# A fused attention and mixture-of-experts kernel: the second and third turns of the first attention stage moved next to score steps, three value products in a row, norm sums in 64-column tiles

## The chip, the cores and the metric

The kernel runs on one core of one Trainium2 chip. The metric is the device time of one execution in microseconds (us), and the time of a kernel is the median over its runs. The core has a matrix engine (TensorE, PE in the profile, with its weight loads as PEld), VectorE (DVE), ScalarE (ACT), GpSimd (POOL), and SyncE (SP), which issues the transfers. Each engine works through its own instructions in order and waits on semaphores for the others.

## The reference

Eight sequences of 512 tokens with 128 features go through four stages, each added to its input after a layer norm: attention a, a mixture of experts, attention b (six layers), the mixture of experts again. The change lies in attention a only:

```python
q, k, v = split(X @ w_qkv, 3);  kk, vk, _, _ = split(X @ w_kvkv, 4)      # 16 heads of 64
SK   = cumsum(outer(kk, vk), over tokens) + sqrt(64) * eye(64)           # a 64 x 64 state per token
norm = sqrt(sum(SK * SK)) + 1e-8
Qn   = einsum('i,ji->j', q, SK / norm)                                   # per token
Qr, Kr = rotary(Qn), rotary(k)
attn = softmax(causal(Qr @ Kr.T / 8))                                    # 512 x 512 per head
out  = (attn @ v) @ w_out + b_out
```

## The kernel before

Attention a takes the heads two at a time (8 pairs) and the sequences one at a time (8), so it has 64 units of work. It is a software pipeline: one pass of the pipeline, called a slot here, makes the inputs (projections, state, keys, query) of one unit and does the softmax part of the unit before it, and the output product of the one before that. The order of the steps in a slot is written out by hand in the class AttentionPlan: SLOT for TensorE, GpSimd and SyncE, ACT for ScalarE and DVE for VectorE. No planner is involved. A sequence of 512 tokens is four tiles of 128 queries, c = 0 to 3. The steps, with their lines:

- P0 to P3 (line 438): projections of X in three passes each. P3 makes k and kk. ScalarE copies them to k_own and kkT (line 650). SyncE then starts two transfers that swap neighbouring rows of k_own into k_swap; on GpSimd P3 is k_sin (line 401), which waits for them, and then keys = k_cos + k_sin (line 405). k_cos is VectorE's (line 702).
- S0 to S3 (lines 571 and 575): scores of tile c against keys 0 to c, into the banks s0 and s1. VectorE takes the row maximum (line 756) and the shift (line 759), ScalarE the exponentials, into prob (line 673).
- T0 to T3 (line 590): the turns, transposes of prob[c % 2] into the banks t0 and t1, which ScalarE copies to probT (line 661). T1 is 8 instructions, T2 12, T3 16.
- W0 to W3 (line 604): value products from probT into the bank z. W0 is 4 instructions, W1 8, W2 12, W3 16. W3 and T3 of a unit lie in the next slot.
- St (lines 506 and 512), Yi, Yj (line 456) and Ys (line 535): state and the query through the state. Ys also gives the vector that VectorE multiplies into zk (line 727) and sums along the tokens into zk_upto (line 730, a scan).
- inc (line 547): the norm sums, small matmuls with a slice of zk_upto as weights and a two-column operand. TensorE waits for the scan ahead of it. VectorE and GpSimd make the square root from it (lines 734 and 409).
- Xn on GpSimd: the next sequence split in two parts, x_hi (line 394) and x_lo (line 397), which the next slot's P0 waits for.
- weights, in the last slot but one of a head pair: VectorE builds w_hi and w_lo for the next pair (lines 688 and 690), ahead of zk and the scan in its order.

The orders, as they stand before:

```python
SLOT = ("P0 T3 S0 P1 W3 inv P2 S1 L outs T0 P3 weights S2 Xn St T1 Yi Yj Ys S3 W0 T2 inc W1 W2").split()
ACT = "P0 T3 S0 P1 P2 inv S1 T0 P3 S2 Ys T1 T2 S3".split()
DVE = "S0 W3 S1 L outs S2 St P3 weights Ys S3 inc rot scale".split()
```

Of the kernel before, what the change touches and what calls it, by code (L numbers as in the profile page):

```python
# [12 lines left out]
ACT = mybir.ActivationFunctionType  # L13
AX = mybir.AxisListType
P = 128
TILES = 4
SEQ = TILES * P
# [192 lines left out]
class AttentionPlan:  # L210
# [1 line left out]

    SLOT = ("P0 T3 S0 P1 W3 inv P2 S1 L outs T0 P3 weights S2 Xn St T1 Yi Yj Ys S3 W0 T2 inc W1 W2").split()
    LEAD = "X P0 P1 P2 L P3 Xn St Yi Yj Ys inc".split()
    ACT = "P0 T3 S0 P1 P2 inv S1 T0 P3 S2 Ys T1 T2 S3".split()
    DVE = "S0 W3 S1 L outs S2 St P3 weights Ys S3 inc rot scale".split()
    FILLS = dict(X="", Xn="", Yi="", Yj="", P0="a0 a1", P1="a2 a0", P2="a1 a2", L="a0 a1", P3="a0 a1", St="a2",
                 Ys="a0 a1", inc="a2", inv="", outs="a2 z", T0="t0 t1", weights="", T1="t0 t1", T2="t0 t1", T3="t0 t1",  # L220
# [13 lines left out]
def attention_block(nc, mem, ins, B):  # L234
# [7 lines left out]
    H, HD, EPS = 16, 64, 1e-8  # L242
# [6 lines left out]
    with ExitStack() as ctx:  # L249
        def sb(name, shape, dt=F32):  # L250
            return ctx.enter_context(nc.sbuf_tensor("a_" + name, shape, dt))
# [29 lines left out]
        row_sum = sb("row_sum", [P, U])  # L281
        inv_sum = sb("inv_sum", [P, U])
        prob = [[sb(f"prob{i}_{h}", [P, SEQ]) for h in range(2)] for i in range(2)]
        probT = [sb(f"probT{i}", [P, 2, SEQ]) for i in range(2)]

        headsT = sb("headsT", [P, SEQ])
        ps = {k: ctx.enter_context(nc.psum_tensor("a_" + k, [P, 512], F32)) for k in ("a2", "t0", "t1", "z")}
# [44 lines left out]
        def rows(h):  # L332
            return slice(h * HD, (h + 1) * HD)

        with nc.Block() as block:
# [79 lines left out]
            def _(pe):  # L415
# [10 lines left out]
                def body(step, slot, sequence):  # L426
# [89 lines left out]
                    elif step == "Yi":  # L516

                        for half in range(2):
                            ready(f"a{half}", "P3")
                        intra(0)  # L520
                    elif step == "Yj":

                        wait(pe, "y_intra", slot, 1)
                        pe.nop(nofuse=True)
                        intra(1)
                    elif step == "Ys":

                        ready("a2", "St")
                        wait(pe, "y_intra", slot, 2)
                        pe.nop(nofuse=True)  # L530
                        for c in range(TILES):
                            for half in range(2):
                                for n in range(2):
                                    for h in range(2):
                                        t = nc.tensor.matmul(yz[side(h, n), n, c, half, :], state[rows(h), c, half, :],
                                                             qv[rows(h), c, n, rows(half)], start=False,
                                                             stop=c == TILES - 1 and half == 1, skip_group_check=True)
                                    if c == TILES - 1 and half == 1:
                                        t.then_inc(filled[f"a{n}"], 1)
                    elif step == "inc":  # L540

                        wait(pe, "zk_sums", slot, 1)
                        free("a2")
                        for c in range(TILES):
                            for r in range(4):
                                at = c * P + 32 * r
                                t = nc.tensor.matmul(ps["a2"][32 * r:32 * (r + 1), 2 * c:2 * c + 2],
                                                     zk_upto[:, at:at + 32], mem["twos_own"][:], start=True, stop=True)
                        t.then_inc(filled["a2"], 1)
                    elif step == "outs":  # L550
                        pe.wait_ge(made_out, slot.layer + 2)
                        banks = ("a2", "z")
                        for bank in banks:
                            free(bank)
                        for c in range(TILES):
                            for h, bank in enumerate(banks):
                                t = nc.tensor.matmul(ps[bank][:, c * P:(c + 1) * P], headsT[rows(h), c * P:(c + 1) * P],
                                                     w_o[rows(h), :], start=True, stop=True)
                                if c == TILES - 1:
                                    t.then_inc(filled[bank], 1)  # L560
                    elif step[0] == "S":
                        c = int(step[1])
                        if c == 0:

                            pe.wait_ge(s["keys"], slot.of("mix") + 2)
                            pe.wait_ge(s["query"], slot.of("mix") + 2)
                        own = slice(c * P, (c + 1) * P)
                        for h in range(2):
                            free(f"s{h}")
                        for h in range(2):  # L570
                            nc.tensor.matmul(ps[f"s{h}"][:, 0:(c + 1) * P], query[slot.parity][rows(1 - h), own],  # L571
                                             keys[slot.parity][rows(1 - h), 0:(c + 1) * P], start=True, stop=False)
                        for half in range(2):
                            for h in range(2):
                                t = nc.tensor.matmul(ps[f"s{h}"][:, c * P + half * HD:(c + 1) * P],  # L575
                                                     mem["ident16"][rows(1 - h), half, :],
                                                     mem["future16"][rows(1 - h), half, half * HD:P],
                                                     start=False, stop=half == 1)
                                if half:
                                    t.then_inc(filled[f"s{h}"], 1)  # L580
                    elif step[0] == "T":
                        c = int(step[1])
                        for bank in ("t0", "t1"):
                            free(bank)
                        for h in range(2):
                            wait_emptied(pe, f"s{h}", slot, f"S{c}") if c < TILES - 1 else wait_free(pe, f"s{h}", slot, "T3")
                            for j in range(c + 1):
                                at = (h * (c + 1) + j) * HD
                                for half in range(2):
                                    t = nc.tensor.transpose(ps[f"t{half}"][:, at:at + HD],  # L590
                                                            prob[c % 2][h][rows(half), j * P:(j + 1) * P],
                                                            mem["ident"][rows(half), rows(half)])
                                    if h == 1 and j == c:
                                        t.then_inc(filled[f"t{half}"], 1)
                    elif step[0] == "W":
                        c = int(step[1])
                        for bank in plan.FILLS[f"T{c}"].split():
                            ready(bank, f"T{c}")
                        if c == 0:
                            free("z")  # L600
                        values = tok[slot.parity if c < TILES - 1 else 1 - slot.parity]
                        for j in range(c + 1):
                            for h in range(2):
                                t = nc.tensor.matmul(ps["z"][rows(h), c * P:(c + 1) * P],  # L604
                                                     values[:, j, P + h * HD:P + (h + 1) * HD],
                                                     probT[c % 2][:, h, j * P:(j + 1) * P],
                                                     start=c == 0 and j == 0, stop=c == TILES - 1 and j == c,
                                                     skip_group_check=True)
                        if c == TILES - 1:
                            t.then_inc(filled["z"], 1)  # L610
# [4 lines left out]
            def _(act):  # L615
# [13 lines left out]
                def body(step, slot, sequence):  # L629
# [27 lines left out]
                    elif step[0] == "T":  # L657
                        c = int(step[1])
                        for half in range(2):
                            full(f"t{half}")  # L660
                            nc.scalar.copy(probT[c % 2][:, :, 0:(c + 1) * P]  # L661
                                           .rearrange("p h (j s n) -> p h j s n", s=2, n=HD)[:, :, :, half, :],
                                           ps[f"t{half}"][:, 0:2 * (c + 1) * HD]
                                           .rearrange("p (h j n) -> p h j n", h=2, n=HD)).then_inc(emptied[f"t{half}"], 1)
# [1420 lines left out]
```

## Time and profile before

| what | value |
|---|---|
| median of 3 runs | 3508.47 us (3507.74 to 3513.45) |
| span of the profiled execution | 3508.2 us |
| attention a, about | 77 to 1393 us of the span |
| TensorE busy in the whole span | 3198.1 us (91%) |
| VectorE, ScalarE, GpSimd busy | 2484.6, 1941.2, 1248.8 us |
| mean granted TensorE clock | 0.973 |

The profiled execution's own time isn't recorded apart from its span. The span of 3508.2 us lies 0.3 us under the median of the runs, so what lies around it is small, and a sum made against the span can be read against the median. A busy share is an average over four stages; what the change is worth is decided in the first of them.

### The profile page before, as it was taken

Reading aid. Unit: us, or ns where it says so; the run is one execution under the profiler, and the core shown is the slowest. Engines: PE = TensorE matmul, PEld = TensorE weight load, DVE = VectorE, ACT = ScalarE, POOL = GpSimd, SP = SyncE. Lnnn points to the kernel's source line nnn. Section 1 sums busy time; section 2 is a strip of 40 time slices with the busy share of each in tenths; the row PEclk is TensorE's granted clock in tenths of the full one; section 3 lists DMA queues with packets and bytes.
Section 4 is the critical chain, followed back from the end, with each engine's and each line's share of the span. In section 5 each row is a group of like instructions: output and inputs, shape, how many; then the busy total and the mean of one; then the engine's idle time right before and its main releaser. Section 6 shows DMA issues by size and latency. Waiting matters only on the chain. (4 is left out here: it accounts for less than half of the span.)

```text
span 3508.2 us, 125238 instructions
## 1 busy us (share of the span) xinstructions
PE 3198.1 (91%) x53104; PEld 2420.4 (69%) x53104; DVE 2484.6 (71%) x6237; ACT 1941.2 (55%) x4014; POOL 1248.8 (36%) x980
## 2 busy tenths in 40 slices
PE   3999999999999998899889999999999999967998
PEld 2777777777777776677666767777776677745776
DVE  4776676677667776777667777777777777757775
ACT  2666666666666665666444555445555554525665
POOL 3333333333333332455513332323323323233554
PEclk9999999999999999999989999999999999988999
DMA  2000000000000000333200000000000000002333
GB/s 94 34 31 27 34 30 31 27 34 30 31 26 34 27 30 20 98 113 109 85 17 3 3 18 3 18 3 3 18 3 18 3 3 3 3 1 83 111 113 107
DMA packets 75861, 129.36 MB, mean 37 GB/s; under 512 B 11312, under 2 KB 21040, under 8 KB 74928
## 3 DMA queue, kind: packets, MB, share of 16 engines
q1 hardware_dynamic: 75312, 121.36, 10.6%
q8 instruction: 428, 7.01, 0.8%
q14 instruction: 121, 0.99, 0.1%
HBM read 85.15 MB, written 2.62 MB: 25 GB/s over the span
## 5 line engine op out<-in xcount | busy, mean ns | idle before, releaser
L673 ACT ACTIVATE a_prob<-a_s,a_shift,a_scale 128x128 f32<-128x128 f32 (+3 forms) x512 | 311.7, 613 | 239.7 <-DVE a_shift L759 228.6
L1783 POOL TENSOR_TENSOR ffn_weighed<-ffn_silu,ffn_shares 128x512 f32<-128x512 f32 x256 | 332.3, 1300 | 266.5 <-ACT ffn_silu L1747 245.7
L756 DVE TENSOR_REDUCE a_neg_max<-a_s 128x2 f32<-128x256 f32 (+3 forms) x256 | 209.2, 817 | 297.7 <-PE a_s L575 297.7
L977 POOL TENSOR_TENSOR t_rstd<-t_var_eps,minus_half 128x4 f32<-128x4 f32 x96 | 97.6, 1017 | 755.1 <-DVE t_var_eps L1352 755.1
L401 POOL TENSOR_TENSOR a_k_sin<-a_k_swap,sin_swap 128x512 f32<-128x512 f32 x64 | 82.8, 1294 | 776.9 <-DMA a_k_swap<-a_k_own 776.9
L1272 ACT COPY t_num<-t_n 128x512 f32<-128x512 f32 x96 | 56.2, 585 | 455.2 <-PE t_n L1059 454.6
L1899 DVE TENSOR_TENSOR ffn_ps_u<-ffn_weighed,ffn_ps_u 128x512 f32<-128x512 f32 x256 | 177.5, 693 | 155.6 <-POOL ffn_weighed L1783 154.2
L1420 DVE TENSOR_TENSOR t_mixed<-t_s,upto 128x512 f32<-128x512 f32 x384 | 238.2, 683 | 14.4 <-PE t_s L1035 12.7
L1747 ACT ACTIVATE ffn_silu<-ffn_ps_g 128x512 f32<-128x512 f32 x272 | 163.3, 600 | 128.8 <-PE ffn_ps_g L1637 112.7
L661 ACT COPY a_probT<-a_t 128x128 f32<-128x128 f32 (+3 forms) x512 | 194.0, 433 | 64.3 <-PE a_t L590 60.9
L1732 ACT CAST ffn_h_hi<-ffn_ps_u 128x512 fp32r<-128x512 f32 x272 | 159.3, 586 | 124.0 <-DVE ffn_ps_u L1899 117.8
L1035 PE MATMUL t_s<-t_phi_q,t_kz 32*128 32x64 f32 x6144 | 205.3, 277 | 20.9 <-issue 20.8
L1035 PEld LDWEIGHTS t_s<-t_phi_q,t_kz 32*128 32x128 f32 x6144 | 191.1, 190 | 31.5 <-issue 27.2
L571 PE MATMUL a_s<-a_keys,a_query 64*128 64x128 f32 (+3 forms) x1024 | 205.0, 477 | 3.7 <-ACT a_prob L673 3.7
L604 PE MATMUL a_z<-a_probT,a_tok 128*64 128x128 f32 x2560 | 189.3, 287 | 2.5 <-ACT a_probT L661 2.5
L1059 PE MATMUL t_n<-t_mixed,t_v_pad 128*32 128x64 f32 x6144 | 184.3, 222 | 6.9 <-DVE t_mixed L1420 5.0
L1875 DVE TENSOR_TENSOR ffn_h_lo<-ffn_ps_u,ffn_h_hi 128x512 fp32r<-128x512 f32 x272 | 186.0, 684 | 0.5 <-ACT ffn_h_hi L1732 0.5
L1195 PE MATMUL t_w<-t_w,t_hid 128*128 128x128 f32 x1536 | 184.2, 278 | 2.1 <-DVE t_hid L1459 2.1
L1195 PEld LDWEIGHTS t_w<-t_w,t_hid 128*128 128x128 f32 x1536 | 175.1, 192 | 7.0 <-issue 3.9
L985 POOL TENSOR_TENSOR t_scaled<-t_xn,t_rows 128x512 f32<-128x512 f32 x96 | 122.2, 1273 | 155.4 <-DVE t_xn L1359 155.4
L1059 PEld LDWEIGHTS t_n<-t_mixed,t_v_pad 128*32 128x32 f32 x6144 | 143.0, 111 | 46.3 <-issue 43.2
L1055 PE MATMUL t_n<-t_phi_q,t_kv 128*32 128x64 f32 x5376 | 159.8, 221 | 0.0
(230 smaller groups left out, 8926.9 us busy)
## 6 DMA issues: line engine op xcount, KB each, us to landing
ffn_shares<-ffn_spread SPq DMA_DIRECT2D x256, 256.0 KB, 3.2
a_k_swap<-a_k_own SPq DMA_DIRECT2D x128, 128.0 KB, 2.1
a_y_swap<-a_y_own SPq DMA_DIRECT2D x128, 128.0 KB, 2.0
a_staged<-in_pairs SPq DMA_DIRECT2D x8, 384.0 KB, 3.1
t_next<-in_t_w SPq DMA_DIRECT2D x12, 256.0 KB, 3.0
t_next_rows<-in_t_rows SPq DMA_DIRECT2D x6, 448.0 KB, 4.1
x<-in_x SPq DMA_DIRECT2D x8, 256.0 KB, 5.0
out<-x SPq DMA_DIRECT2D x1, 2048.0 KB, 8.7
```

The source lines that it names most:

```text
L571: nc.tensor.matmul(ps[f"s{h}"][:, 0:(c + 1) * P], query[slot.parity][rows(1 - h), own], keys[slot.parity][rows(1 - h), 0:(c + 1) * P], sta ...
L604: t = nc.tensor.matmul(ps["z"][rows(h), c * P:(c + 1) * P], values[:, j, P + h * HD:P + (h + 1) * HD], probT[c % 2][:, h, j * P:(j + 1) * ...
L661: nc.scalar.copy(probT[c % 2][:, :, 0:(c + 1) * P] .rearrange("p h (j s n) -> p h j s n", s=2, n=HD)[:, :, :, half, :], ps[f"t{half}"][:, ...
L673: nc.scalar.activation(prob[c % 2][h][:, 0:(c + 1) * P], ps[f"s{h}"][:, 0:(c + 1) * P], ACT.Exp, bias=shift[:, k:k + 1], scale=scale[slot. ...
L756: nc.vector.tensor_reduce(neg_max[:, two], ps_s[:, :, 0:(c + 1) * P], AX.X, ALU.max, negate=True).then_inc(s["negs"], 1)
L1035: mm = nc.tensor.matmul(ps[f"s{r}"][:, u * SPAN:(u + 1) * SPAN], kz[t][strip(r), u, :, :].rearrange("p h n -> p (h n)"), phi_q[parity][t][ ...
L1059: mm = nc.tensor.matmul(ps[bank][strip(r), at], v_pad[:, u, 4 * t + r, :, :].rearrange("p h n -> p (h n)"), mixed[t][r][:, u, :], start=u ...
L1195: t = nc.tensor.matmul(ps["w1"][:, chunk(c)], hid[f][:, chunk(c)], w_2[:, f, :], start=f == 0, stop=f == FT - 1)
L1420: nc.vector.tensor_tensor(mixed[t_][r][:], ps[f"s{r}"][:].rearrange("p (u n) -> p u n", u=SPANS), mem["upto"][:].unsqueeze(1).broadcast_to ...
L1783: nc.gpsimd.tensor_tensor(weighed[n % 2][:], silu[n % 2][:], shares[k % RING][:], ALU.mult).then_inc(weighed_done, 1)
L1875: nc.vector.tensor_tensor(h_lo[n % 3][:], ps_u[n % 3][:], h_hi[n % 3][:].bitcast(F32), ALU.subtract).then_inc(lo_done, 1)
L1899: nc.vector.tensor_tensor(ps_u[n % 3][:], (weighed if i else silu)[n % 2][:], ps_u[n % 3][:], ALU.mult).then_inc(hid_done, 1)
```

## The change

Three things are changed, all in attention a.

1. The order of the steps. T1 moves from behind St to the place ahead of S2. T2 moves from behind W0 to the place right behind S3, and W1 moves ahead of inc. On ScalarE T1's copies move ahead of S2 and Ys. VectorE's order stays.
2. probT gets a third buffer, so that T2's copies don't overwrite what W0 still reads: buffers 0, 1 and 2 hold 4, 2 and 3 tiles, and the index is c % 3 instead of c % 2.
3. inc is made of 8 matmuls with 64 columns of zk_upto as weights instead of 16 with 32.

```diff
-    SLOT = ("P0 T3 S0 P1 W3 inv P2 S1 L outs T0 P3 weights S2 Xn St T1 Yi Yj Ys S3 W0 T2 inc W1 W2").split()
+    SLOT = ("P0 T3 S0 P1 W3 inv P2 S1 L outs T0 P3 weights T1 S2 Xn St Yi Yj Ys S3 T2 W0 W1 inc W2").split()
-    ACT = "P0 T3 S0 P1 P2 inv S1 T0 P3 S2 Ys T1 T2 S3".split()
+    ACT = "P0 T3 S0 P1 P2 inv S1 T0 P3 T1 S2 Ys T2 S3".split()
-        probT = [sb(f"probT{i}", [P, 2, SEQ]) for i in range(2)]
+        probT = [sb(f"probT{i}", [P, 2, (TILES, 2, 3)[i] * P]) for i in range(3)]
                         for c in range(TILES):
-                            for r in range(4):
-                                at = c * P + 32 * r
-                                t = nc.tensor.matmul(ps["a2"][32 * r:32 * (r + 1), 2 * c:2 * c + 2],
-                                                     zk_upto[:, at:at + 32], mem["twos_own"][:], start=True, stop=True)
+                            for half in range(2):
+                                at = c * P + HD * half
+                                t = nc.tensor.matmul(ps["a2"][rows(half), 2 * c:2 * c + 2],
+                                                     zk_upto[:, at:at + HD], mem["twos_own"][:], start=True, stop=True)
-                                                     probT[c % 2][:, h, j * P:(j + 1) * P],
+                                                     probT[c % 3][:, h, j * P:(j + 1) * P],
-                            nc.scalar.copy(probT[c % 2][:, :, 0:(c + 1) * P]
+                            nc.scalar.copy(probT[c % 3][:, :, 0:(c + 1) * P]
```

## Rows read from the trace of the kernel before

**Rows 1.** One build slot: busy us (and count) per engine, granted clock, DMA share, GB/s.

```profile
375.00:388.00 13.00, 10.25 (x130) 7.75 (x123) 9.26 (x15) 5.87 (x13) 5.74 (x4) 0.74 0.06 21
```

**Rows 2.** Waits in attention a: waiter, cause, total us, times, longest.

```profile
PEld a_a L438 <- POOL a_x_lo L397: 4.6, 13, 0.4
PE a_a L547 <- DVE a_zk_upto L730: 39.1, 61, 3.0
```

**Rows 3.** Timeline of TensorE: start, us, work, count, [idle before]; an ordinary slot.

```profile
724.13 0.92 PE L571 MATMUL a_s<-a_keys,a_query 64*128 64x384 f32 x4
...
725.06 0.57 PE L506 MATMUL a_a<-a_tok 128*64 128x64 f32 x12
...
726.17 0.46 PE L590 MATMUL a_t<-ident,a_prob 64*128 64x64 f32 x8
726.56 0.69 PE L456 MATMUL a_a<-a_lin,a_tok 64*64 64x64 f32 x32
...
730.86 0.59 PE L590 MATMUL a_t<-ident,a_prob 64*128 64x64 f32 x12
731.80 0.43 PE L547 MATMUL a_a<-twos_own,a_zk_upto 128*32 128x2 f32 x32 [0.36 <-DVE a_zk_upto L730]
732.17 1.31 PE L604 MATMUL a_z<-a_probT,a_tok 128*64 128x128 f32 x20
733.41 0.50 PE L438 MATMUL a_a<-a_x_hi,a_w_hi 128*128 128x512 f32 x1
...
735.01 0.71 PE L590 MATMUL a_t<-ident,a_prob 64*128 64x64 f32 x16
735.56 0.44 PE L571 MATMUL a_s<-a_keys,a_query 64*128 64x128 f32 x4
...
737.26 1.09 PE L604 MATMUL a_z<-a_probT,a_tok 128*64 128x128 f32 x16
...
744.26 0.92 PE L571 MATMUL a_s<-a_keys,a_query 64*128 64x384 f32 x4
```

**Rows 4.** Timeline of VectorE, the same slot.

```profile
727.44 1.27 DVE L702 TENSOR_TENSOR a_k_cos<-a_k_own,cos 128x512 f32<-128x512 f32 x1
...
730.29 1.45 DVE L730 TENSOR_TENSOR_SCAN a_zk_upto<-ones,a_zk 128x512 f32<-128x512 f32 x1
```

**Rows 5.** Timeline of GpSimd, the same slot.

```profile
726.89 1.27 POOL L401 TENSOR_TENSOR a_k_sin<-a_k_swap,sin_swap 128x512 f32<-128x512 f32 x1 [11.79 <-DMA a_k_swap<-a_k_own]
728.84 1.27 POOL L405 TENSOR_TENSOR a_keys<-a_k_cos,a_k_sin 128x512 f32<-128x512 f32 x1 [0.68 <-DVE a_k_cos L702]
730.06 0.60 POOL L394 CAST a_x_hi<-xT 128x512 fp32r<-128x512 f32 x1
730.81 2.00 POOL L397 TENSOR_TENSOR a_x_lo<-xT,a_x_hi 128x512 fp32r<-128x512 f32 x1
```

**Rows 6.** Timeline of ScalarE: copies of T3, second exponential of S1.

```profile
735.75 1.07 ACT L661 COPY a_probT<-a_t 128x512 f32<-128x512 f32 x2
...
742.10 0.56 ACT L673 ACTIVATE a_prob<-a_s,a_shift,a_scale 128x256 f32<-128x256 f32 x1
```

**Rows 7.** Timeline of GpSimd in a slot whose keys came late.

```profile
334.74 1.27 POOL L405 TENSOR_TENSOR a_keys<-a_k_cos,a_k_sin 128x512 f32<-128x512 f32 x1 [0.68 <-DVE a_k_cos L702]
335.96 1.59 POOL L394 CAST a_x_hi<-xT 128x512 fp32r<-128x512 f32 x1
337.70 1.27 POOL L397 TENSOR_TENSOR a_x_lo<-xT,a_x_hi 128x512 fp32r<-128x512 f32 x1
```

**Rows 8.** The scan on VectorE in that slot.

```profile
335.92 1.23 DVE L730 TENSOR_TENSOR_SCAN a_zk_upto<-ones,a_zk 128x512 f32<-128x512 f32 x1
```

**Rows 9.** TensorE in that slot: the next P0.

```profile
339.02 0.50 PE L438 MATMUL a_a<-a_x_hi,a_w_hi 128*128 128x512 f32 x1
```

**Rows 10.** Groups from 200 to 1200 us: count, busy us, mean ns of one.

```profile
L506 PE MATMUL a_a<-a_tok 128*64 128x64 f32 x588 | 27.9, 230 | 0.0
...
L547 PE MATMUL a_a<-twos_own,a_zk_upto 128*32 128x2 f32 x1536 | 21.2, 175 | 31.7 <-DVE a_zk_upto L730 31.5
```

## The prediction

> **What bounds the kernel now.** I read the waits first, then one slot engine by engine. TensorE is busy nearly without a pause in a slot's timeline [rows 3], so it looks like the bound. The table of waits shows one wait that returns in every slot: the norm sums (inc, line 547) wait for VectorE's scan, 61 times, 39.1 us in all, 3.0 at most [rows 2]. In the timeline of an ordinary slot of 20.13 us (724.13 to 744.26) the wait is 0.36 us [rows 3]; the long ones are those of the slots that build weights. The reader is to see that this wait closes a loop through four engines. From the scan's end at 731.74 (730.29 + 1.45) [rows 4], inc starts at 731.80, W1 and W2 follow at 732.17, and the next P0 starts at 733.41, 1.61 us behind inc's start [rows 3]. P0 leads without a stall to P3, P3 to k_own, its transfer, k_sin, keys, x_hi [rows 5] and back to the scan. So what counts is what TensorE does between the scan's end and P0, and what sets the scan's end.
>
> What sets the scan's end isn't TensorE alone. In the ordinary slot x_hi runs 730.06 to 730.66, the scan is recorded from 730.29 to 731.74, and x_lo needs 2.00 us to 732.81 [rows 4, 5]. In the slot with late keys the scan (335.92, 1.23 us) is recorded beside an x_hi that takes 1.59 instead of 0.60, and x_lo behind it takes 1.27 [rows 7, 8]. One of two such neighbours is stretched by about the length of the other, whichever came second. So they take turns: 0.60 + 1.08 from x_hi's start to the scan's end in the first case (730.06 to 731.74), and in the second the scan ends 1.14 behind keys' end (336.01 to 337.15). The same shows at k_cos: it is issued at 727.44, inside k_sin (726.89 to 728.16), and ends 0.55 behind it, at 728.71 [rows 4, 5].
>
> The Trainium skill, page "SBUF — State Buffer", section "SBUF: two separate sides", has this as an exclusive lock between GpSimd and a VectorE instruction with two SBUF inputs: the first to start holds the port pair for the whole instruction. By that rule the trace agrees, with the 2.00 us of x_lo, and a scan issued earlier in the shade of keys or x_hi ends no earlier.
>
> **The change part by part.**
>
> *T1 ahead of S2.* T1 costs 0.39 us where it stands (726.17 to 726.56, 8 instructions) [rows 3]. T3, right ahead of a score step with the same 64-row tiles, costs 0.55 for 16 (735.01 to 735.56) [rows 3], 0.034 each, so T1 should cost 0.27 to 0.39 there; I take 0.30. It needs nothing that is late. S2 and all that hangs on it shift by 0.30: its maximum and exponentials, VectorE's state, and k_cos, issued at 727.74 instead of 727.44. k_sin, bound to the transfer behind P3, doesn't shift and ends at 728.16, so k_cos still queues behind it and ends at 728.71 [rows 4, 5]. Cost: nothing while the shift is below 0.72 (728.16 − 727.44); every microsecond beyond goes into keys, x_hi, the scan and P0. T1's copies on ScalarE fall where it waits for S2's maximum.
>
> *T2 behind S3, W0 and W1 behind it.* T2 has ScalarE's two copies behind it, three quarters as wide as T3's, which take 1.07 [rows 6]. They start when T2 ends and now have W0, W1 and inc ahead of W2 as cover, over 1.1 us. If that cover were gone, W2 would wait for what is left of them. TensorE's work ahead of inc grows by W1: 8 of 20 instructions of a 1.24 us group (732.17 to 733.41), 0.062 each, 0.50 [rows 3]. It loses the changes of tile shape around T1 and T2. If none of those is worth anything, inc would be reached at 731.95 (T2's end 731.45 plus 0.50), 0.15 later than now; if T1 saves 0.09 and St, S3, W0 and T2 as much or a little less each, some 0.3 in all, at about 731.6, and the wait for the scan at 731.80 stays. I take the latter: TensorE's savings ahead of inc vanish in the wait, because the scan's end is tied to x_hi. Bounds: 0 to 0.15 lost.
>
> *The Trainium skill on that part.* The page "TensorEngine Tiling (Array Packing)", section "Available Configurations", Key Properties, states that a change of tiling mode drains TensorE. The cheaper turn beside a score step agrees. Taken alone it would pay some 0.3 us in every slot.
>
> *inc with 64 columns.* Before: 32 instructions (two per matmul), 0.37 us from its start to W1 (731.80 to 732.17), (0.43 − 0.175)/31 = 0.008 each with the 0.175 of one taken off [rows 3, 10]. After: 16. The trace shows no 64-column load beside a two-column operand. Nearest rows: St's matmuls of shape 128*64, 12 in 0.57 us with 0.23 for one, so (0.57 − 0.23)/11 = 0.031 each and 0.50 for 16 [rows 3, 10]; and, if only the count matters, 16 × 0.008 = 0.13. I take 0.50, since the shape is St's and both halves load twice the columns: inc becomes 0.13 *longer* than 0.37. Above: 0.60, with a change of shape on top.
>
> *After the scan.* Before 0.37 + 1.24 = 1.61. After 0.50 + 12 × 0.062 = 0.50 + 0.74 = 1.24. Gain 0.37 in an ordinary slot. Two gates lie behind: x_lo ends at 732.81 and P0 can't start before about 732.86, which allows 0.55 [rows 3, 5]; T3's copies end at 736.82, tied to the scan, and W3 starts at 737.26, so with 0.05 for the signal 0.39 is allowed [rows 3, 6]. If TensorE's shorter way lets the scan pass ahead of x_hi, P0 waits for x_lo as in the late slot, at keys' end plus about 3.01 (336.01 to 339.02) [rows 7, 9]: 730.11 + 2.96 to 3.01 = 733.07 to 733.12, a gain of about 0.3. So 0.35 whichever goes first.
>
> *Late slots.* In 13 slots P0 already waits for x_lo [rows 2]: in the one shown x_lo ends at 338.97 and P0 starts at 339.02 [rows 7, 9]. There W1's move buys nothing; P0 stays tied to the transfer. I put 0, bounds 0 to 0.3.
>
> *Build slots.* In 7 slots the hole ahead of inc stays (scan bound to VectorE's weight building) and the work behind it shrinks by the same 0.37. Where the clock falls behind the hole (0.74 in the stretch of one) [rows 1], that work runs at the 1.2 GHz level and the saving nearly doubles: 0.5 on average. The hole stays about as long, so the falls do, with ±4 us for which of them come.
>
> *The third probT buffer* costs nothing: same copies, same sizes, and it takes the wait off T2's copies.
>
> **Sum.** 63 slots less 7 building and 13 late are 43: 43 × 0.35 = 15.1. Building: 7 × 0.5 = 3.5. Late: 0. Two or three late slots may lose 0.5 where k_cos now falls behind k_sin: −1. Together 17.6, rounded to 17. Against the span 3508.2: 3491; the median lies 0.3 above, which is nothing here. Bounds with this mechanism: inc at 0.60 and 0.05 lost ahead of it, (43 + 7) × 0.22 = 11, less 4 for the clock, gives 3501; inc at 0.13, held to 0.39 by W3, 43 × 0.39 + 7 × 1.0 + 13 × 0.3 = 28, gives 3480.
>
> **The rivals.**
>
> *A, no change worth the name (about 3505).* k_cos is moved one to one with S2, and its length of 1.27 is its own and not a queue behind k_sin. Then keys, x_hi and the scan come 0.30 later and the gain is 0.35 − 0.30 = 0.05 a slot, 3 us. Against it: the scan, x_hi and x_lo take turns, and k_cos with its two inputs in SBUF should be no different [rows 4, 5, 7, 8]. For it: both numbers come from one pattern. 14%.
>
> *B, slower (about 3522).* T1 stalls ahead of S2, or the shape change costs more than I think, and S2 slips by 1.3 instead of 0.3. From 0.72 the loop is lengthened one for one: 0.58 less the gain of 0.35 is 0.23 a slot in 63 slots, 14 us. It decides from a slip of 1.07 (0.72 + 0.35). Against it: T1's input, S1's last exponential, ends at 742.66, and T1's new place is at 744.26, 1.6 later [rows 3, 6]. 6%.
>
> *C, the full saving (about 3478).* The scan isn't tied to x_hi, TensorE's 0.3 of shape changes come on top, and only W3's gate holds back: more than 0.5 a slot, some 30 us. For it: the waits table names VectorE alone. Against it: in the late slot the scan recorded at 335.92 is followed by an x_lo that alone sets P0. 10%.
>
> *D, a floor per instruction.* If inc's time went by the number of instructions, halving it would save 0.13 to 0.18 in every slot; with W3's gate the sum is 43 × 0.39 + 7 × 0.7 = 22, 3486. 10%, inside my range. The Trainium skill, page "TensorE: Matmul & The Clock Gate", section "Part 1: The HAM clock gate", states that matmul starts never come closer than about 25 ns; by it 32 become 16 and 0.4 us go. The 0.008 us of [rows 3] disagrees for four column tiles at once, and the measurement decides.
>
> **How the numbers follow.** Forecast mechanism 60%, with 3484 to 3500 as its own range; A 14, B 6, C 10, D 10. A change of 0.2%, 7 us, is about what a measurement can tell from none, so the border is 3501.5. Faster: forecast, C and D nearly whole, some of A: 0.79. Same: most of A and the edge of the forecast, 0.15. Slower: 0.06. The range that leaves out most of B and the far ends of A and C is 3480 to 3504.
>
> **What would show it.** inc's 16 instructions span about 0.5 us to W2; P0 starts 1.3 us behind the scan's end, not 1.67; ordinary slots last 19.8 us instead of 20.13; inc still waits 0.1 to 0.4 us for the scan; the scan's end stays 1.08 behind x_hi's end or keys' end; k_cos still ends 0.55 behind k_sin; more slots have P0 released by x_lo. Wrong it would be if k_cos ends 0.3 later, if W3 waits for T3's copies in most slots, or if inc no longer waits.

## The result: slower by 0.7%

The changed kernel takes 3535.69 us (median of 4 runs, 3532.17 to 3539.25), the kernel before beside it 3510.96 us. The ratio is 1.0072, interval 1.0058 to 1.0086. Forecast was 3491 us: the sign was wrong, and the time lies outside the range. The loss is all in attention a: from the second P0 to the last but one the stage took 1259.7 us before and 1283.4 us after in the profiled executions, 23.7 more.

An undisturbed slot is as short as the prediction made it, by the second of the two ways that it had named. These are TensorE, VectorE and GpSimd in such a slot after, from S2 on (start, us, work; they answer to [rows 3], [rows 4] and [rows 5]):

```profile
525.88 0.87 PE L571 MATMUL a_s<-a_keys,a_query 64*128 64x384 f32 x4
...
532.06 0.88 PE L604 MATMUL a_z<-a_probT,a_tok 128*64 128x128 f32 x12
532.77 0.61 PE L547 MATMUL a_a<-twos_own,a_zk_upto 128*64 128x2 f32 x16
533.23 0.85 PE L604 MATMUL a_z<-a_probT,a_tok 128*64 128x128 f32 x12
534.56 0.50 PE L438 MATMUL a_a<-a_x_hi,a_w_hi 128*128 128x512 f32 x1 [0.48 <-POOL a_x_lo L397]
```

```profile
529.15 1.02 DVE L702 TENSOR_TENSOR a_k_cos<-a_k_own,cos 128x512 f32<-128x512 f32 x1
...
531.47 1.22 DVE L730 TENSOR_TENSOR_SCAN a_zk_upto<-ones,a_zk 128x512 f32<-128x512 f32 x1
```

```profile
528.35 1.27 POOL L401 TENSOR_TENSOR a_k_sin<-a_k_swap,sin_swap 128x512 f32<-128x512 f32 x1 [11.58 <-DMA a_k_swap<-a_k_own]
530.31 1.27 POOL L405 TENSOR_TENSOR a_keys<-a_k_cos,a_k_sin 128x512 f32<-128x512 f32 x1 [0.68 <-DVE a_k_cos L702]
531.51 1.58 POOL L394 CAST a_x_hi<-xT 128x512 fp32r<-128x512 f32 x1
533.24 1.27 POOL L397 TENSOR_TENSOR a_x_lo<-xT,a_x_hi 128x512 fp32r<-128x512 f32 x1
```

k_cos starts later and still ends 0.55 behind k_sin (530.17 against 529.62). The scan now goes ahead of x_hi, x_lo ends at 534.51, and P0 starts 2.98 behind keys' end, where I had put 2.96 to 3.01. P0 thus waits for x_lo and not for TensorE's own work: it starts 1.87 us behind the scan's end (532.69), where 1.3 was forecast. Such slots last 19.80 to 19.94 us. But there are only 10 below 19.9 among 61, and the median slot takes 20.86 us, before 20.17.

The waits show where the rest goes (waiter, cause, total us, times, longest; they answer to [rows 2]):

```profile
PEld a_a L438 <- POOL a_x_lo L397: 41.7, 47, 2.3
...
PE a_a L547 <- DVE a_zk_upto L730: 28.2, 24, 2.7
...
DVE a_y_sin L740 <- DMA a_y_swap<-a_y_own: 8.0, 15, 1.1
PE a_s L571 <- issue: 5.5, 12, 1.0
...
PE a_a L535 <- issue: 2.2, 6, 0.6
```

P0's wait for x_lo is up to 2.3 us long instead of 0.4. VectorE waits for y_swap, which it never did before. A slow slot shows the beginning of it: ScalarE's k_own, SyncE's two transfers from it, and GpSimd, which gets them.

```profile
590.06 0.59 ACT L650 COPY a_k_own<-a_a 128x512 f32<-128x512 f32 x1 [0.46 <-PE a_a L438]
```

```profile
590.67 0.47 SPq L355 DMA_DIRECT2D a_k_swap<-a_k_own  x1
591.18 0.60 SPq L356 DMA_DIRECT2D a_k_swap<-a_k_own  x1
```

```profile
595.42 1.27 POOL L401 TENSOR_TENSOR a_k_sin<-a_k_swap,sin_swap 128x512 f32<-128x512 f32 x1 [13.47 <-DMA a_k_swap<-a_k_own]
596.86 1.27 POOL L405 TENSOR_TENSOR a_keys<-a_k_cos,a_k_sin 128x512 f32<-128x512 f32 x1 [0.17 <-POOL a_k_sin L401]
```

k_own ends at 590.65 and k_sin starts 4.77 us later. In an undisturbed slot it is 2.76. I call the difference the lateness of k_swap. Its sum over 64 units is 12.8 us before and 33.5 us after; more than 1 us late are 4 units before and 17 after. Here is what the transfer engines did in that slot from 590.7 to 595.4, in 40 slices (first line the busy share in tenths), and which queues moved something (packets, MB, share):

```profile
DMA  0000000004964037950000000101010000000000
...
q1 hardware_dynamic: 160, 0.26, 15.9%
q8 instruction: 1, 0.02, 2.4%
```

And before, the ordinary slot from 724.2 to 727:

```profile
DMA  0000000000000006999841005997941002000000
...
q1 hardware_dynamic: 160, 0.26, 25.6%
q14 instruction: 1, 0.01, 0.7%
```

The two halves of k_swap are the two blocks of digits. After them there is a trickle of single packets until 594.8, eight of 2048 bytes one behind the other, which before doesn't have: 8 of 128 such packets are the share of one of the 16 engines, which is still working it off. The difference is one packet of queue 8. The trace has its size, 16384 bytes, and its time, 1.83 us in this slot, about 1 us elsewhere: a block of program code. Queue 8 brings such blocks in the stretch 77 to 1393 us, before 190, after 180, and 190 with the new order alone:

```profile
q8 instruction: 190, 3.11, 1.0%
```

```profile
q8 instruction: 180, 2.95, 1.0%
```

The count goes with TensorE's instructions. Before, the trace has 768 of them in a slot (744 matmuls and weight loads, 24 of semaphores), three blocks at 256. The 64-column tiles take 32 away, 736, which is 2.9 blocks. So before, the borders of the blocks come back at the same places of every slot; after, they walk 32 instructions a slot, with a period of 8 slots, and pass through the transfers of k_swap and y_swap. The Trainium skill, page "Runtime: NRT & Kernel Launch", section "Instruction fetch mechanics", says that code is refilled in blocks of 16 KiB, 256 instructions, over a queue of the sequencer's own, and that this is mostly hidden. By the first the trace agrees (16384 bytes, and 256 instructions of TensorE recorded for each block in this stretch, 255.6 before and 256.5 after); that it is hidden isn't so where a block falls on a transfer that the loop waits for.

There is a second loss behind the first: the clock. In one late slot P0 waits 2.10 us for x_lo, and in the 3.4 us behind it TensorE's granted clock is 0.51, the 1.2 GHz level:

```profile
643.72 0.50 PE L438 MATMUL a_a<-a_x_hi,a_w_hi 128*128 128x512 f32 x1 [2.10 <-POOL a_x_lo L397]
...
647.15 0.64 PE L571 MATMUL a_s<-a_keys,a_query 64*128 64x128 f32 x4
```

```profile
644.10:647.50 3.40, 3.40 (x26) 2.46 (x26) 1.18 (x4) 1.28 (x3) 1.62 (x1) 0.51 0.00 0
```

From P0 to S0 it takes 3.43 us, against 2.15 in the ordinary slot of [rows 3]. In the 61 slots of the stage the clock stood at the lower level for 30.5 us in 7 stretches before, and for 53.6 us in 12 after. Four of the 12 lie at the P0 behind a unit whose k_sin was 1.8 to 2.3 us late; before has none there. At half speed the 23.1 us more are worth at most 12 us, an estimate.

### The profile page after: what moved, and what is told of

Its sections match the earlier page's. It is cut to its first block and busy times, and to the rows that moved or that the text cites. A ratio compares the mean times of both kernels' runs of the same rounds, so it can differ in the third digit from the quotient of the medians.

```text
span 3537.5 us, 123190 instructions
## 1 busy us (share of the span) xinstructions
PE 3198.1 (90%) x52080; PEld 2428.9 (69%) x52080; DVE 2493.3 (70%) x6237; ACT 1942.3 (55%) x4014; POOL 1258.0 (36%) x980
```

## The experiments

All ratios are against the kernel before on the same chip. "Late" counts the units with k_sin more than 2.96 us behind k_own's end (0.2 us late), and in brackets those over 1 us late, of 64 in the profiled execution. The wait for y_swap is VectorE's in total.

| kernel | instructions in a slot, more once | ratio (interval) | late | wait for y_swap, us |
|---|---|---|---|---|
| before | 768 | 1 | 19 (4) | 0 |
| after | 736 | 1.0072 (1.0058 to 1.0086) | 29 (17) | 8 |
| order_only | 768 | 0.9965 (0.9952 to 0.9978) | 29 (0) | 0 |
| inc_only | 736 | 1.0042 (1.0026 to 1.0058) | 28 (13) | 9 |
| after_fill | 768 | 1.0058 (1.0046 to 1.0070) | 55 (36) | 0 |
| before_fill | 800 | 1.0032 (1.0021 to 1.0043) | 27 (16) | 12 |
| before_pad192 | 768, 192 | 1.0026 (1.0013 to 1.0039) | 64 (33) | 0 |
| order_pad128 | 768, 128 | 1.0025 (1.0013 to 1.0037) | 4 (0) | 15 |
| order_pad160 | 768, 160 | 1.0166 (1.0151 to 1.0182) | 64 (64) | 0 |
| after_fill_pad192 | 768, 192 | 1.0163 (1.0141 to 1.0184) | 61 (60) | 1 |
| order_pad32 | 768, 32 | 0.9948 (0.9936 to 0.9961) | 15 (0) | 0 |
| order_pad64 | 768, 64 | 0.9990 (0.9977 to 1.0002) | 5 (0) | 15 |
| before_pad32 | 768, 32 | 1.0002 (0.9989 to 1.0015) | 6 (0) | 0 |
| after_pad128 | 736, 128 | 1.0028 (1.0015 to 1.0042) | 30 (22) | 5 |
| after_fill_pad64 | 768, 64 | 0.9939 (0.9920 to 0.9958) | 10 (0) | 1 |
| after_xn | 736 | 0.9905 (0.9885 to 0.9925) | 32 (20) | 15 |
| order_pad32_xn | 768, 32 | 0.9818 (0.9802 to 0.9834) | 14 (0) | 0 |

The 17 traces together have 1088 units. In 285 k_sin is over 1 us late, and in 283 of these a fetch of queue 8 began 0.6 to 2.4 us behind k_own's end. Of the 564 units without a fetch from 1.6 us before k_own's end to 2.7 behind it, 38 are over 0.2 us late.

**The two halves of the change, alone.** order_only has the new order and probT, and inc as before:

```diff
-                            for half in range(2):
-                                at = c * P + HD * half
-                                t = nc.tensor.matmul(ps["a2"][rows(half), 2 * c:2 * c + 2],
-                                                     zk_upto[:, at:at + HD], ...)
+                            for r in range(4):
+                                at = c * P + 32 * r
+                                t = nc.tensor.matmul(ps["a2"][32 * r:32 * (r + 1), 2 * c:2 * c + 2],
+                                                     zk_upto[:, at:at + 32], ...)
```

> The new order and the third probT buffer, but inc with 32-column tiles as before, so TensorE's program again has 768 instructions in a slot (744 of matmuls and 24 of semaphores in the trace) instead of 736. Theory 1 (the code fetches: TensorE's program comes in blocks of 16 KB, 256 instructions of 64 B, one such block takes about 1 us on one transfer engine and holds up a k_swap or y_swap beside it; 768 is three blocks, so the fetches stay at the same places of every slot, 736 isn't, so they walk through the slot): faster than before, 3485 to 3500 us, with at most 20 slots in which k_swap lands more than 3.0 us behind k_own's end. Theory 2 (the order itself is what costs: T1 ahead of S2 makes k_cos, keys or the score steps late): about as slow as after, 3530 us. Theory 3 (the 64-column tiles are slow in themselves): faster than before, but no fewer late slots than the 29 of after.

Measured 3502.45 us, 12 us faster by the ratio. The order isn't what costs. There were 29 late units here too, but none by more than 0.9 us. In itself the time is a little outside the range; the kernel before took 3518 us on that chip, and by the ratio it is inside. The count wasn't met: faster with 29 late units is what theory 3, the tiles, had foretold, and this run alone doesn't exclude it.

inc_only is the opposite diff, applied to the kernel before.

> The old order, inc with 64-column tiles alone: 736 instructions in a slot. Theory 1 (code fetches): slower than before by 20 to 45 us, with about 30 late landings of k_swap, since nothing of the order's gain of 0.3 us a slot stands against them. Theory 2 (the order costs): within 10 us of before. Theory 3 (the tiles are slow in themselves, 0.13 us behind the scan in each of 63 slots): slower by about 8 us, with as many late slots as before.

Measured 3532.74 us, +15 us by the ratio. Too much for the tiles themselves (inc to W1 takes 0.49 us instead of 0.36, in 63 slots 8 us), less than I expected of the fetches; 28 late units. Order and tiles alone make −12 and +15; together they make +25. They don't add up, which fits a cost that hangs on where the borders fall.

**Same length of a slot by filling.** In both, 8 small matmuls (32 instructions) are added ahead of the wait in inc:

```diff
-                        wait(pe, "zk_sums", slot, 1)
                         free("a2")
+                        for r in range(8):
+                            nc.tensor.matmul(ps["a2"][32 * (r % 4):32 * (r % 4 + 1), 16:18], mem["ident"][:, 0:32],
+                                             mem["twos_own"][:], start=True, stop=True)
+                        wait(pe, "zk_sums", slot, 1)
```

> The kernel before, and the same 8 small matmuls more in every inc: 800 instructions in a slot. They fit in the 0.36 us for which TensorE waits for the scan anyway. Theory 1 (code fetches): slower than before by 20 to 50 us, with about 30 late landings of k_swap, the fetches walking through the slot the other way with a period of 8 slots. Theories 2 and 3 (order, tiles): the same as before within 0.2%.

Measured 3528.54 us, +11 us, with 27 late units: the direction of the first theory, half its size. The rivals would have it unchanged.

> The changed kernel, and 8 small matmuls more in every inc, 32 instructions, ahead of the wait for the scan and written to columns of the bank that nobody reads: again 768 instructions in a slot. Theory 1 (code fetches): faster than after although it does more, 3485 to 3505 us, the fetches at the same places in every slot. Theories 2 and 3 (order, tiles): no faster than after, and slower by up to 0.27 us a slot where the wait doesn't cover the extra work.

Measured 3538.70 us: missed. The fetches did lock, but in a bad place: in 36 units one began 1.0 to 1.7 us behind k_own's end, and 55 units were late. By its time alone the run fits the rivals, which foretold no gain on after. A whole number of blocks fixes the place; it doesn't say that the place is good. That had to be tried by moving the place alone.

**The place of the borders alone.** A pad of n instructions, once, at the start of TensorE's program of attention a:

```diff
                 begin(pe, "y_intra")
+                for r in range(n // 4):
+                    nc.tensor.matmul(ps["a2"][32 * (r % 4):32 * (r % 4 + 1), 16:18], mem["ident"][:, 0:32],
+                                     mem["ident"][:, 0:2], start=True, stop=True)
```

> The kernel before, with 192 instructions more (48 small matmuls, under 3 us) once, at the start of TensorE's program of attention a. Nothing in a slot is changed, it keeps its 768 instructions; only the place at which the borders of the 256-instruction blocks fall moves, by 64 instructions later in every slot. Theory 1 (code fetches collide with the swaps by their place): the time moves by much more than the 2 us of the extra work, most likely slower by 15 to 60 us, with 30 or more of the 64 landings of k_swap later than 3.0 us (19 before). Rivals (order, tiles, or fetches as a load without a place): slower by at most 3 us, with about 19 late landings.

Measured 3527.94 us, +9 us, less than expected, but all 64 units late. The kernel before bears a lateness well: where k_sin comes after k_cos, keys no longer wait 0.68 us for k_cos but 0.17 for k_sin. And where keys are late the scan passes ahead of x_hi, so P0 starts 3.01 us behind keys' end instead of 3.30 ([rows 3], [rows 5], [rows 7] and [rows 9]); after the change it is 2.98 already in an undisturbed slot, and that reserve is spent.

> The new order with the old 32-column inc (order_only), and 128 instructions more once at the start, which moves the borders by half a block to where the changed kernel had its undisturbed slots of 19.8 us. Theory 1: faster than order_only by 5 to 20 us, fewer than 10 late landings, 3480 to 3497 us. Rivals: order_only plus 1 to 3 us.

Measured 3529.62 us: missed. k_swap is in time (4 late), as foretold, but the fetches now fall on y_swap, and TensorE itself stands still inside Ys, 50 times. I had looked at one of the two transfers only. Its waits, and one of those inside Ys:

```profile
PE a_a L538 <- issue: 19.9, 50, 0.9
...
DVE a_y_sin L743 <- DMA a_y_swap<-a_y_own: 15.0, 25, 1.1
```

```profile
127.73 1.15 PE L538 MATMUL a_a<-a_qv,a_state 64*64 64x64 f32 x61
129.14 0.33 PE L538 MATMUL a_a<-a_qv,a_state 64*64 64x64 f32 x3 [0.26 <-issue]
```

TensorE waits for no semaphore in this row of 64. Counted through the trace, 45 of the 46 gaps of 0.25 us or more are at TensorE's instruction 193 or 194 modulo 256, while the start of Ys moves from 71 to 78; in after it is 6 of 7, at the same two numbers. So the standstill belongs to a place in the blocks of code, and not to one in Ys.

> As order_pad128 with 160 instructions, so that the borders fall 96 later in a slot than in order_only. Theory 1: also a time of its own, not that of order_only plus 2 us; faster than order_only by 5 to 20 us if no border falls into the transfers. Rivals: order_only plus 1 to 3 us.

Measured 3577.37 us, a time of its own indeed, but in the other direction: 2.0% slower than order_only for 160 small instructions once. All 64 units are late by more than 1 us, and the clock stands at the lower level for 80.0 us in the 61 slots (order_only 31.1), 17 times at the P0 behind a unit 1.6 to 2.1 us late. Its k_own and k_sin in one slot, 4.55 us apart (474.87 + 0.59 to 480.01):

```profile
474.87 0.59 ACT L653 COPY a_k_own<-a_a 128x512 f32<-128x512 f32 x1 [0.47 <-PE a_a L441]
```

```profile
480.01 1.27 POOL L401 TENSOR_TENSOR a_k_sin<-a_k_swap,sin_swap 128x512 f32<-128x512 f32 x1 [13.26 <-DMA a_k_swap<-a_k_own]
481.45 2.18 POOL L405 TENSOR_TENSOR a_keys<-a_k_cos,a_k_sin 128x512 f32<-128x512 f32 x1 [0.17 <-POOL a_k_sin L401]
```

> The changed kernel filled up to 768 instructions in a slot (after_fill, which was slow with its fetches locked on the transfer of k_swap in 36 slots), and 192 instructions more once, so that they lock 64 instructions later. Theory 1: faster than after_fill by 30 to 55 us and faster than after, with few late landings, about 3485 to 3505 us, with the same 64-column tiles and more work. Rivals (the order, the tiles, or the added work make it slow): as slow as after_fill, 3538 us, plus 2.

Measured 3577.70 us: missed the same way, 61 late units. 192 instructions ahead of the loop move the borders 192 earlier in a slot, which is 64 later with the next block. That isn't the direction that frees k_swap; 64 earlier is, as after_fill_pad64 below shows.

> The new order with the 32-column inc (order_only), with 32 instructions more once at the start: the borders fall 32 instructions earlier in a slot. In order_only the fetch came at 8.4 or at 10.9 us behind P0, and k_own is ready at 10.85, so the later of the two just touches the transfer (29 late landings by 0.2 to 0.7 us). Theory 1 (code fetches by their place): fewer late landings, under 12, and faster than order_only by 2 to 12 us. Rival (the pad shows no rule, or only the extra work): order_only within 3 us.

Measured 3494.35 us; 0.17% better than order_only, 6 us, as expected, but the intervals of the two touch (0.9952 to 0.9978 and 0.9936 to 0.9961), so that the rival's 3 us isn't excluded; 15 late units, where I had under 12.

> As order_pad32 with 64 instructions. Theory 1: the fetch lies wholly ahead of k_own, under 10 late landings, and the fetch behind it at about 14 to 15 us has to miss y_swap: within 10 us of order_pad32, either way, and faster than before by 10 to 30 us. Rival: order_only within 3 us.

Measured 3508.20 us. k_swap is free (5 late), y_swap isn't (15 us): 0.4% or 15 us behind order_pad32, where 10 were given, and not faster than before: missed.

> The kernel before with 32 instructions more once at the start. Theory 1: its 19 late landings go down to under 10, which is worth up to 3 us, so the same or faster than before by up to 0.2%. Rival: slower by 0 to 3 us, 19 late landings.

Measured 3512.00 us, the same; 6 late units instead of 19. In the kernel before they cost next to nothing.

> The changed kernel, 736 instructions in a slot, with 128 more once. Theory 1: since its borders walk by 32 instructions a slot through all places with a period of 8 slots, where they start matters little: within 8 us of after (about 3530 to 3545 us here), while the same kind of pad moved the kernels with 768 by 10 to 75 us. Rival (a pad moves any kernel, for another reason than the place of the borders): as far from after as the pads moved the others, over 15 us.

Measured 3522.35 us, 0.44% or 15 us faster than after by the ratios, with as many late units (30). This misses the 8 us and lies at the rival's border (over 15). So the walk doesn't level out the start entirely. The sum of lateness is the same (34.4 us against 33.5), so it isn't what differs; the clock stood at the lower level for 40.0 us instead of 53.6, which can be worth up to 7 us, an estimate, and the wait for y_swap is 3 us shorter. The two were measured against the kernel before on different chips, and what part that has stays open.

> The changed kernel with its 64-column tiles, filled up to 768 instructions in a slot, and 64 more once. Without the 64 more its fetches began 1.0 to 1.3 us behind k_own's end in 36 slots (3538.7 us), with 192 more at 1.2 to 1.6 us (3577.7 us). Theory 1 (the place of the code fetches): 64 instructions earlier lets the fetch end ahead of the transfer, under 15 landings of k_swap later than 3.0 us, 3495 to 3515 us, faster than after although it has the same tiles and 32 instructions more a slot. Rival (64-column tiles are what makes it slow): 3530 us or more.

Measured 3495.47 us, as expected: the change's own 64-column tiles, its order and 32 instructions more in every slot, and it is 47 us faster than after, 79 faster than after_fill_pad192, by the ratios. The rival, that the tiles are what makes the change slow, foretold 3530 us or more and falls. The tiles are no slower in the whole than the old ones (order_pad32, 0.9948, and this, 0.9939, overlap): their 0.13 us lies in the shade of x_lo, whose end P0 follows by less than 0.1 us in most slots of both (53 and 45 of 60).

**What is left of the loop: x_lo.** GpSimd splits the next X ahead of k_sin, while it waits for k_swap:

```diff
+    POOL = "X Xn P3 inc".split()
-                pipeline(pool, plan, weights_in, weights_out, body)
+                pipeline(pool, plan, weights_in, weights_out, body, plan.POOL)
```

> order_pad32, the fastest so far, and on GpSimd the split of the next X (x_hi, x_lo) ahead of k_sin instead of behind keys, in the time for which GpSimd waits for k_swap. If the port shared by the scan, keys, x_hi and x_lo and the wait of P0 for x_lo (56 slots, 25 us of TensorE's waits in order_pad32) are what is left of the loop, the wait of P0 for x_lo goes to nothing, the scan ends 0.3 to 0.5 us earlier, and the kernel is 10 to 25 us faster than order_pad32. If W3's wait for T3's copies or the query takes over, under 10 us.

Measured 3452.98 us, ratio 0.9818: 64 us faster than before, 1.3% or 46 us faster than order_pad32, twice what I expected. GpSimd in one slot:

```profile
713.73 0.61 POOL L395 CAST a_x_hi<-xT 128x512 fp32r<-128x512 f32 x1 [8.92 <-PE a_a L442]
714.49 1.27 POOL L398 TENSOR_TENSOR a_x_lo<-xT,a_x_hi 128x512 fp32r<-128x512 f32 x1
716.64 1.27 POOL L402 TENSOR_TENSOR a_k_sin<-a_k_swap,sin_swap 128x512 f32<-128x512 f32 x1 [0.88 <-DMA a_k_swap<-a_k_own]
718.59 1.27 POOL L406 TENSOR_TENSOR a_keys<-a_k_cos,a_k_sin 128x512 f32<-128x512 f32 x1 [0.68 <-DVE a_k_cos L706]
```

x_lo ends at 715.76, ahead of k_sin, so neither costs anything. P0 no longer waits for x_lo (0 slots), and the wait for the scan is

```profile
PE a_a L551 <- DVE a_zk_upto L734: 11.1, 10, 1.9
```

against 19.6 us in order_pad32. The median slot falls from 20.00 to 19.49 us, some 30 us over the stage. The clock stands at the lower level for 8.9 us instead of 40.7 in the 61 slots, which is worth up to 16 us, an estimate: TensorE's longest wait for the scan is 1.9 us instead of 3.0. The two together come to about the 46.

> The changed kernel with the same move of x_hi and x_lo on GpSimd alone, 736 instructions in a slot. Theory 1: it gains what the wait for x_lo cost, 10 to 25 us, but keeps its late landings (about 30) and the loss from them, so it stays behind order_pad32_xn by 15 to 40 us. Rival (the wait for x_lo is the whole reason why the change is slow): as fast as order_pad32_xn plus 8 us for the wider tiles.

Measured 3484.97 us, ratio 0.9905. It gains 1.7% on after, over twice the expectation again, and stays 32 us behind order_pad32_xn, with 32 late units, as foretold. Of these 20 are over 1 us late, and yet the clock no longer falls behind any of them (13.7 us at the lower level in the 61 slots, instead of 53.6). So the change was slow for two reasons that meet: the walking fetches, and a loop in which a lateness of k_swap goes through keys, x_hi and x_lo to P0, and at P0, where it is long, into the clock too.

## Why the prediction was wrong, point by point

- **What bounds the kernel.** The loop from the scan over P0, P3, k_swap and keys back was right, and so was its port: x_hi, x_lo, keys and the scan take turns, and k_cos ends 0.55 behind k_sin.
- **T1 ahead of S2.** Taken at 0.30, measured 0.30. k_cos hid it, so rivals A and B fell.
- **T2, W0 and W1.** T2's copies are no bound, which was right. That TensorE's savings ahead of inc vanish in the wait for the scan was not: the scan came earlier, ahead of x_hi, and the wait was left in 24 slots instead of 61. "... if inc no longer waits" stood among the signs of being wrong, and it half came.
- **After the scan.** P0 was to start 1.24 us behind inc's start, and starts 1.79 behind it (532.77 to 534.56), more than the 1.61 of before, as x_lo holds it. The way by keys' end and x_lo, priced beside it at a gain of 0.3, is the one that came. That both ways had about the same price is why the slot's length was met.
- **inc.** Taken at 0.50 and 0.13 longer, measured 0.49 and 0.13. Rival D fell: its time doesn't go by the count of instructions. But I priced the 16 instructions less (with their weight loads 32 in the trace) by their duration only. What they did to the program's length wasn't in the sum.
- **Ordinary slots.** Forecast 19.8, measured 19.80 to 19.94 where nothing disturbs them. order_only with a pad of 32, at −18 us, and after_fill_pad64, with the change's own tiles, at −21 us, show that the sum of 17 was there to be had.
- **Late slots: the step that failed.** "In 13 slots P0 already waits for x_lo" ... "There W1's move buys nothing; P0 stays tied to the transfer. I put 0, bounds 0 to 0.3." I took the transfer's lateness as given and as the same after the change, and never asked what made it late. It was TensorE's own code. After the change there were 29 late units instead of 19, 17 instead of 4 by more than 1 us; the sum of lateness rose by 20.7 us, VectorE waited 8.0 us for y_swap, and TensorE 7.7 us for nothing that the profile shows in S2, S3 and Ys. Against order_only the stage is 33.8 us longer; these three (19.7, 8.0 and 7.7) come to 35.4, and the clock's 22.5 us more at the lower level would add up to 11. So they don't all go into the time in full, and what each is worth isn't shown. That TensorE waits for its code inside Ys is borne out by the count in order_pad128; for the 5.5 us in S2 and S3 it is argued, not shown.
- **Build slots and the clock.** "The hole stays about as long, so the falls do, with ±4 us for which of them come." The build slots kept their falls. But four came in ordinary slots, where the sum had none, behind P0's long waits for x_lo; with them the time at the lower level rose from 30.5 to 53.6 us.
- **The range** reached to 3504, to hold most of rival A. The one slower rival, B at 3522, was one in which S2 slips. Both took their price from the order of the steps, and the loss came from elsewhere.

## What to carry to other kernels

Where a long unrolled loop lives on small transfers, count the engine's instructions in a turn: with a multiple of 256 (768 here) TensorE's code fetches stayed in about one place, and with 736 or 800 they walked. A change of the count, even one that saves work, and a pad in front of the loop, are edits with a price of their own, up to 2% here; try an edit with two or three pads before believing its time. Better than finding the place is a loop that bears a late transfer: giving GpSimd the work that waits for nothing ahead of the work that waits for the transfer was worth more than the whole change.

## What the runs showed of the hardware

- A 16384-byte block of code took 0.9 to 1.8 us on one transfer engine. A transfer of 256 KB in two parts that it met landed up to 2.3 us late (k_sin 5.05 us behind k_own's end instead of 2.76).
- In the 17 traces a fetch that began 1.0 to 1.7 us behind k_own's end went with a lateness of 1.0 to 2.3 us (221 units), one that began up to 0.4 us behind it with 0.2 to 0.8 us (65 units).
- Behind a wait of 2.10 us ahead of P0, TensorE's granted clock was 0.51 for 3.4 us, and the work from P0 to S0 took 3.43 us instead of 2.15.
- TensorE stood still for 0.26 us and more inside a row of 64 matmuls in which it waits for no semaphore, in 45 of 46 cases at instruction 193 or 194 modulo 256 (order_pad128).
- 160 small matmul instructions, run once, made a 3.5 ms kernel 2.0% slower (75 us from median to median, on different chips; 71 by the ratios).
- A matmul instruction with 64 columns of weights and a two-column operand took 31 ns (16 in 0.49 us), one with 32 columns 11 ns (32 in 0.36 us). That the loading of the wider weights sets this is argued, not shown.
